# Attention outputs stored per batch in 4 KB pieces, and read back four heads at a time

### What is the reference?

```python
x = x + down(silu(gate(x)) * up(x))                  # each with its LoRA part
q, k = rope(rmsnorm(x @ Wq.T)), rope(rmsnorm(x @ Wk.T))
kc, vc = k_cache[block_table], v_cache[block_table]  # 512 cached keys a batch, 32 new ones
scores = einsum('bqhd,bkhd->bhqk', q, concat(kc, k)) * SCALE    # each key head for 4 q heads
probs = softmax(where(valid, scores, -1e30))
o = einsum('bhqk,bkhd->bqhd', probs, concat(vc, v))
out = x + einsum('bse,de->bsd', o.reshape(b, s, HQ * D), Wo)
```

### What was edited?

`oo` holds two batches instead of two tiles, and `o_s` is laid out by batch, then head, then token. The store is issued after every batch, behind that body's loads, with 128 pieces of 4 KB. In the last stage the loads bring four heads for half of the batches at a time, 1 MB in pieces of 512 bytes. The first of them waits for the stores of 30 batches, the second for all; the residual is loaded behind these two and added in the second head. The loop over heads is written out, and ScalarE and VectorE read a head in pieces of 32 elements.

```diff
-                def store_o(j, odd):
-
-                    sp.wait_ge(o_done, NU * (j + 1))
-                    sp.dma_start(o_s[:, :, bass.ds(P * j, P)], oo[:, odd, :, :]).then_inc(o_stored[odd], 16)
+                def store_o(b, i):
+
+                    sp.wait_ge(o_done, HK * (b + 1))
+                    nc.sync.sem_inc(o_seen, 1)
+                    sp.dma_start(o_s[:, bass.ds(b, 1), :].rearrange("d o x -> d (o x)"),
+                                 oo[:, i, :, :].rearrange("p n s -> p (n s)")).then_inc(o_stored[i], 16)
...
-                        if m == 1 and not first(j):
-                            store_o(j - 1, 1 - odd)
...
                         load_vn(b, 1)
+                        if m > 0 or not first(j):
+                            store_o(b - 1, (m + 1) % 2)
 
                 tiles(sp, body)
-                store_o(NT - 1, (NT - 1) % 2)
+                store_o(B - 1, (B - 1) % 2)
...
-                def copy_o(odd):
-                    def copy(j, k):
-                        u, i, m, h = NU * j + k, k % 2, k // HK, k % HK
-
-                        a.wait_ge(pv_done, u + 1)
-                        if k == 0:
-                            ge(a, o_stored[odd], 8 * (j - odd))
-                        nc.scalar.activation(oo[:, odd, REP * h:REP * (h + 1), S * m:S * (m + 1)],
-                                              pO[i][:, 0:QR].rearrange("p (r s) -> p r s", s=S), ACT.Copy).then_inc(o_done, 1)
-                    return copy
+                def copy_o(j, k):
+                    u, i, m, h = NU * j + k, k % 2, k // HK, k % HK
+
+                    a.wait_ge(pv_done, u + 1)
+                    if h == 0:
+                        ge(a, o_stored[m % 2], 16 * (HALF_BT * j + m // 2))
+                    nc.scalar.activation(oo[:, m % 2, REP * h:REP * (h + 1), :],
+                                         pO[i][:, 0:QR].rearrange("p (r s) -> p r s", s=S), ACT.Copy).then_inc(o_done, 1)
 
                 def body(j, odd, more):
                     for k in steps(more):
                         back(copy_t, j, k, COPY)
-                        back(copy_o(odd if k >= OUT else 1 - odd), j, k, OUT)
+                        back(copy_o, j, k, OUT)
...
-        on = sb("o_in", [P, 2, T])
+        on = sb("o_in", [P, 2, B, REP, S])
...
+        bh = B // 2
+        by_batch = lambda x: x.rearrange("p (b s) -> p b s", s=S)
...
             def _(sp):
-                def body(n, odd, i, last):
+                def load(c):
                     for h in range(2):
-                        ge(sp, ol_done, 2 * (n - 2) + h + 1)
-                        if h == 1 and isinstance(n, int) and n == 0:
+                        ge(sp, ol_done, 2 * REP * (c - 2) + 2 * (REP - 1) + h + 1)
+                        if c == 0:
                             for z in range(2):
-                                sp.wait_ge(o_stored[z], 16 * NT // 2)
-                        sp.dma_start(on[:, odd, half(h)], o_s[:, bass.ds(n, 1), half(h)].rearrange("d o t -> d (o t)"))\
-                            .then_inc(on_full[odd][h], 16)
-
-                sp.wait_ge(o_stored[0], 16 * NT // 2)
+                                sp.wait_ge(o_stored[z], 16 * (B // 2 - 1 if h == 0 else B // 2))
+                        sp.dma_start(on[:, c % 2, bh * h:bh * (h + 1)].rearrange("p b r s -> p b (r s)"),
+                                     o_s[:, bh * h:bh * (h + 1), REP * S * c:REP * S * (c + 1)])\
+                            .then_inc(on_full[c % 2][h], 16)
+
+                load(0)
                 sp.dma_start(res[:, :, :], x1_s[:, :, :]).then_inc(res_full, 16)
-                heads(sp, body)
+                for c in range(1, HK):
+                    load(c)
                 for t in range(NT):
...
+                def round_w(n):
                     ge(a, head_done, n - 1)
-                    nc.scalar.activation(wh[:, odd, :], woT[:, bass.ds(n, 1), :].rearrange("p o e -> p (o e)"), ACT.Copy)\
-                        .then_inc(wh_done, 1)
+                    nc.scalar.activation(wh[:, n % 2, :], woT[:, n, :], ACT.Copy).then_inc(wh_done, 1)
+
+                def round_o(n, h):
+                    c, r = n // REP, n % REP
+                    a.wait_ge(on_full[c % 2][h], 16 * (c // 2 + 1))
+                    nc.scalar.activation(by_batch(oh[:, n % 2, half(h)]), on[:, c % 2, bh * h:bh * (h + 1), r, :], ACT.Copy)\
+                        .then_inc(oh_done, 1)
+
+                for n in range(HQ):
+                    round_w(n)
                     for h in range(2):
-                        a.wait_ge(on_full[odd][h], 16 * i + 16)
-                        nc.scalar.activation(oh[:, odd, half(h)], on[:, odd, half(h)], ACT.Copy).then_inc(oh_done, 1)
-
-                heads(a, body)
+                        round_o(n, h)
...
+                def rest_o(n, h):
+                    c, r = n // REP, n % REP
+                    dve.wait_ge(oh_done, 2 * n + h + 1)
+                    nc.vector.tensor_tensor(by_batch(ol[:, n % 2, half(h)]), on[:, c % 2, bh * h:bh * (h + 1), r, :],
+                                            by_batch(oh[:, n % 2, half(h)].bitcast(F32)), ALU.subtract).then_inc(ol_done, 1)
...
+                for n in range(HQ):
+                    i, last = n % 2, n == HQ - 1
                     pe.wait_ge(wl_done, n + 1)
-                    opens = isinstance(n, int) and n == 0
                     for t in range(NT):
                         at = slice(P * t, P * (t + 1))
                         if t % (NT // 2) == 0:
                             pe.wait_ge(ol_done, 2 * n + t // (NT // 2) + 1)
-                        nc.tensor.matmul(acc[:, t, :], oh[:, odd, at], wh[:, odd, :], start=opens, stop=False)
-                        if opens:
+                        if n == 1 and t == 0:
+                            pe.wait_ge(res_full, 16)
+                        nc.tensor.matmul(acc[:, t, :], oh[:, i, at], wh[:, i, :], start=(n == 0), stop=False)
+                        if n == 1:
                             for k in range(KD):
                                 nc.tensor.matmul(acc[:, t, P * k:P * (k + 1)], res[:, k, at], ident[:, :], start=False,
                                                  stop=False, skip_group_check=True)
...
-            o_s=nc.dram_tensor("o_s", (P, HQ, T), F32).ap(),
+            o_s=nc.dram_tensor("o_s", (P, B, HQ * S), F32).ap(),
...
-            keep["oo"] = outputs.enter_context(nc.sbuf_tensor("oo", [P, 2, HQ, P], F32))
+            keep["oo"] = outputs.enter_context(nc.sbuf_tensor("oo", [P, 2, HQ, S], F32))
```

More of the change, by code:

```diff
@@ L1119, in attend @@
         ptn_hi, ptn_split = sem("ptn_hi"), sem("ptn_split")
-        pv_done, o_done = sem("pv_done"), sem("o_done")
+        pv_done, o_done, o_seen = sem("pv_done"), sem("o_done"), sem("o_seen")
         NU = BT * HK
@@ L1416, in body, with rest_w @@
+                for n in range(HQ):
+                    round_w(n)
                     for h in range(2):
-                        a.wait_ge(on_full[odd][h], 16 * i + 16)
-                        nc.scalar.activation(oh[:, odd, half(h)], on[:, odd, half(h)], ACT.Copy).then_inc(oh_done, 1)
-                heads(a, body)
+                        round_o(n, h)
             @block.vector
             def _(dve):
-                def body(n, odd, i, last):
+                def rest_w(n):
                     dve.wait_ge(wh_done, n + 1)
-                    nc.vector.tensor_tensor(wl[:, odd, :], woT[:, bass.ds(n, 1), :].rearrange("p o e -> p (o e)"),
-                                            wh[:, odd, :].bitcast(F32), ALU.subtract).then_inc(wl_done, 1)
+                    nc.vector.tensor_tensor(wl[:, n % 2, :], woT[:, n, :], wh[:, n % 2, :].bitcast(F32), ALU.subtract)\
+                        .then_inc(wl_done, 1)
@@ L1428, in body @@
+                def rest_o(n, h):
[4 more added lines that the diff above has]
+                for n in range(HQ):
+                    rest_w(n)
                     for h in range(2):
-                        dve.wait_ge(oh_done, 2 * n + h + 1)
@@ L1430, in body @@
-                        nc.vector.tensor_tensor(ol[:, odd, half(h)], on[:, odd, half(h)],
-                                                oh[:, odd, half(h)].bitcast(F32), ALU.subtract).then_inc(ol_done, 1)
-                heads(dve, body)
+                        rest_o(n, h)
                 for t in range(NT):
@@ L1451, in body @@
                                                  stop=False, skip_group_check=True)
-                        nc.tensor.matmul(acc[:, t, :], oh[:, odd, at], wl[:, odd, :], start=False, stop=False)
-                        mm = nc.tensor.matmul(acc[:, t, :], ol[:, odd, at], wh[:, odd, :], start=False, stop=last)
+                        nc.tensor.matmul(acc[:, t, :], oh[:, i, at], wl[:, i, :], start=False, stop=False)
+                        mm = nc.tensor.matmul(acc[:, t, :], ol[:, i, at], wh[:, i, :], start=False, stop=last)
                         if last:
```

(2 more changed lines are left out.)

### Where does the old version spend its time?

One profiled execution on the slowest core, in us unless ns is written; L12 is line 12 of the kernel. 1 busy time (PEld: TensorE's weight loads), 2 busy tenths in 40 slices (PEclk: granted clock), 3 DMA queues, 4 the chain that ended last, 5 costly groups with the idle time before them and its releaser, 6 DMA issues. The chain is left out here.

```text
span 1724.5 us, 30330 instructions
## 1 busy us (share of the span) xinstructions
PE 1587.2 (92%) x8798; PEld 1315.5 (76%) x8798; DVE 942.5 (55%) x2432; ACT 769.6 (45%) x2409; POOL 353.8 (21%) x413
## 2 busy tenths in 40 slices
PE   7799999998999999997998989898899989869999
PEld 6677776445777777886887888897888888758887
DVE  4211111514888888843766766676666767623333
ACT  2211111103555556643655655565565656523332
POOL 1100000002655566612111211111111112000000
PEclk9899999998999999998999999999999999979999
DMA  4300010003554555568788887979787978642333
GB/s 160 81 25 24 25 66 25 22 25 101 166 167 140 164 155 174 178 217 288 253 244 266 250 279 231 283 241 292 228 278 230 286 234 280 187 147 90 94 96 109
DMA packets 248032, 293.22 MB, mean 170 GB/s; under 512 B 29433, under 2 KB 185241, under 8 KB 247769
## 3 DMA queue, kind: packets, MB, share of 16 engines
q1 hardware_dynamic: 228776, 223.44, 42.4%
q0 software_dynamic: 18432, 67.12, 11.3%
q10 hardware_dynamic: 688, 1.07, 0.2%
HBM read 232.82 MB, written 58.72 MB: 169 GB/s over the span
## 5 line engine op out<-in xcount | busy, mean ns | idle before, releaser
L1320 PE MATMUL pS<-kg,qb 128*128 128x288 f32 (+1 forms) x1024 | 295.0, 412 | 60.9 <-DMA qb<-q_s 50.3
L1229 ACT ACTIVATE pr<-pr,nmax 128x544 f32<-128x544 f32 x256 | 192.1, 750 | 273.7 <-DVE nmax L1277 273.7
L1343 PEld LDWEIGHTS pO<-pT,vg 128*128 128x128 f32 x2048 | 277.0, 197 | 20.1 <-DMA vn<-v_s 4.5
L1343 PE MATMUL pO<-pT,vg 128*128 128x128 f32 x2048 | 279.1, 281 | 3.7 <-DMA vn<-v_s 3.6
L1277 DVE CUSTOM_DVE_ANT_0 pr<-pS,mask 128x544 f32<-128x544 f32 x256 | 185.4, 724 | 143.4 <-PE pS L1320 137.5
L1320 PEld LDWEIGHTS pS<-kg,qb 128*128 128x128 f32 x1024 | 182.8, 199 | 98.4 <-issue 47.4
L1045 PE MATMUL pp<-wTh_q,xh 128*128 (+1 forms) x384 | 161.2, 420 | 22.3 <-DVE kg L938 12.7
L976 POOL TENSOR_TENSOR kg<-kg,woT 128x256 f32<-128x256 f32 x160 | 151.4, 967 | 139.2 <-DVE kg L938 139.2
L1329 PE MATMUL pP<-ident,pr 128*128 128x128 f32 x1024 | 164.3, 284 | 0.0
L1047 PE MATMUL pp<-wTh_q,xl 128*128 (+1 forms) x384 | 151.6, 395 | 0.0
L1046 PE MATMUL pp<-wTl_q,xh 128*128 (+1 forms) x384 | 151.1, 394 | 0.0
(11 more groups left out here) (171 smaller groups left out, 2779.8 us busy)
## 6 DMA issues: line engine op xcount, KB each, us to landing
kg<-kc_s SPq DMA_DIRECT2D x512, 128.0 KB, 3.4
q_s<-qvo SPq DMA_DIRECT2D x64, 256.0 KB, 2.3
qb<-q_s SPq DMA_DIRECT2D x64, 256.0 KB, 5.6
o_s<-oo SPq DMA_DIRECT2D x8, 2048.0 KB, 14.2
o_in<-o_s SPq DMA_DIRECT2D x64, 256.0 KB, 2.7
vn<-v_s SPq DMA_DIRECT2D x192, 64.0 KB, 3.3
kn<-in_L_cond_k_cache_dram SPq DMA_DIRECT2D x16, 512.0 KB, 4.4
kc_s<-ko SPq DMA_DIRECT2D x16, 512.0 KB, 3.5
```

The source lines that it names most:

```text
L1229: nc.scalar.activation(pr[:, k % 4, 0:NKEY], pr[:, k % 4, 0:NKEY], ACT.Exp, bias=nmax[:, i:i + 1], scale=-1.0, accum_out=total[:, i:i + 1] ...
L1320: mm = nc.tensor.matmul(pS_keys[:, keys], qb[h // HH][:, h % HH, :], kg[m % 2][:, first_page:end_page, h, :], start=True, stop=True)
L1343: nc.tensor.matmul(out, vg[m % 2][:, c, HD * h:HD * (h + 1)], pT[:, i, P * c:P * (c + 1)], start=(c == 0), stop=False)
```

### What were the times without the change?

| | |
|---|---|
| time, median of 3 runs | 1723.39 us (1718.94 to 1723.71) |
| profiled execution, its own time | 1726.51 us |
| its span | 1724.5 us |
| TensorE busy in the span | 1587.2 us, 92% |
| 980 to 1070 us (attention): TensorE busy, granted clock, DMA share, GB/s | 80.41 of 90 us, 0.95, 0.83, 257 |
| 1521 to 1537 us (between the stages): the same | 0.12 of 16 us, 0.55, 0.96, 328 |
| 1600 to 1640 us (last stage): the same | 40.00 of 40 us, 1.00, 0.33, 103 |
| stores of `oo` | 8 of 2048 KB, median 14.2 us from issue to landing |

### What was predicted before the run?

The prediction took TensorE to bound the attention stage, idling there for loads. From 1723.4 us it took 21 us for that stage and 6 us for the gap before the last stage: 1696 us, 8 in 10 between 1678 and 1714.

### Did it help?

New time over old: 0.9732, so faster.

The changed kernel takes 1675.64 us (median of 4 runs, 1673.15 to 1677.33), the kernel before 1721.97 us in the same comparison: ratio 0.9732, with a 95% interval of 0.9711 to 0.9752.

A forecast was written before the change was run, and what follows sets the result against it.

The forecast's parts named there:

- The mechanism of the waits: Attention stage: a 2 MB store makes SyncE's next load issue in 6.28 us, delaying key loads; TensorE then waits 5.70 us.
- The 40 us put on them: Attention stage: seven stores at 5.7 us each cause 40 us of TensorE's 58.6 us of waits.
- The first term: Attention stage: 40 us of waits go, 0.8 us given back in each of 24 batches, 19 us; gain 21 us.
- The gap between the stages: Before the last stage: TensorE's 16.34 us wait shrinks to some 9 us, 7 us gained, 1 us perhaps given back.
- the later residual: Last stage, second head: the residual, loaded later, may give 1 us back.
- The way to a slower end: Attention stage: without engine slack, per-batch stores delay every key load 2 us, 62 us against 46 gained, about 1739 us; slower 0.05.

### Why the prediction had the direction right and the size wrong

**Main cause, shown.** A store of 4,096 pieces held up the loads queued behind it, the keys and the q of the next batch came late, and TensorE waited at the start of that batch. Seven stores inside the attention stage did this, for 39.0 us of waiting; the matmuls, at the lower clock behind such waits, took some 14 us more. With 4 KB pieces but still 2 MB at a time the stage fell from 722.7 to 686.0 us, with 512 byte pieces but 0.5 MB at a time to 681.5 us; with both changes it is 680.2 us. With 0.5 MB in 4,096 pieces of 128 bytes the hold came back after nearly every batch, and the stage took 760.2 us. So it is the number of pieces in one store that matters here, not its bytes or the size of a piece alone. The time that a store takes of the DMA engines does not explain it either: the 128 byte store took 4.0 us of all 16 engines, the harmless one of 2 MB in 4 KB pieces 5.1 us.

**The mechanism of the waits: right, but for what came last.** The prediction read the 6.28 us that the load behind a store took to issue as the cause of the wait of 5.70 us one batch later. With the change that load issues in 0.35 us, the key pages are out after 13.1 us instead of 18.7 us, and the seven waits are gone. The 40 us put on them, from one wait that was looked at, were 39.0 us. The prediction also held that late key pages fit the wait as well as q, after which it is named. The keys did come late, but in all seven waits the half of q that stands behind them in the queue landed last, 0.9 to 1.1 us after the last key page.

**The first term mis-sized: what is given back.** The prediction put 0.8 us on each of the 24 batches that now carry a store and had none, 19 us, because the DMA engines were 0.83 busy; no figure of the trace gave the 0.8 us. The waits fell by 28.8 us instead of 39.0 us, so 10.2 us came back. With no store in the stage at all it took 671.1 us, 9.1 us less than the 680.2 us with the change: some 0.3 us for each of 31 stores. Its waits were still 28.0 us against 33.4 us, so only about half of the 10.2 us came from the stores. A mean busy share of 0.83 did not show the room in the slot where the store was put.

**The second term was missing: the clock.** The prediction counted the wait alone, 5.7 us a store. Behind such a wait the granted clock was at its lower level for some 5 us, then 1.00. With most long waits gone, the same score, value and transpose matmuls took 14.7 us less busy time (7.4 + 4.4 + 2.9 us; 13.9 us with overlaps counted once). This is most of the gain that was not forecast: the stage was forecast at 40 - 19 = 21 us, and measured it is 39.0 - 10.2 + 14.7 = 43.5 us by these figures and 42.5 us by its start and end.

**The gap between the stages: slightly under.** 6 us were forecast, 7 from the shorter loads and 1 given back by the later residual. The wait of TensorE fell from 16.34 to 8.09 us, 8.25 us, and the residual cost nothing.

**The way to a slower end did not come.** Engines without slack, 2 us on every key load, would have cost 62 us; the stores cost some 9 us in the whole stage.

**Another queue, and larger stores.** With the old store moved to ScalarE's queue, SyncE's loads were still held up (3.71 us instead of mostly 1.3 us for the new values), and only 15.9 us of the 42.5 us came. The Trainium skill, "DMA: Bandwidth & Descriptors", section "Issuing engines are not separate DMA queues", says that DMAs started from different engines run on the same 16 DMA engines, and that starting them from several engines saves only the time to initiate, usually small beside the DMA itself. The trace fits the shared engines. On the time to initiate it agrees for 57 of the 64 q loads of the kernel before (at most 0.50 us); the seven behind a store of 4,096 pieces took 3.57 to 7.61 us. The Trainium skill, "DMA: Bandwidth & Descriptors", section "Rules for kernel authors", asks for at least 1 MiB per DMA for the highest bandwidth. Here stores of 0.5 MB in the same 512 byte pieces left the stage 41.2 us shorter than stores of 2 MB (681.5 against 722.7 us): what counted was how late the loads behind them came.

**What stays open.** Why many pieces hold up the issue of later loads, on another queue too, and from which number on: no store between 1,024 pieces (at most 0.81 us to issue the next q load) and 4,096 (up to 7.61 us) was tried. Loads show the same sign. The changed kernel's last stage loads 1 MB in 2,048 pieces of 512 bytes; the fourth such load, close behind three others and the residual, took 7.33 us to issue, and those later, in pairs, at most 1.48 us. With pieces of 8 KB none took over 0.45 us. TensorE waited for none of these issues.

### What carries over to other kernels?

Count the pieces of a store that shares the DMA engines with loads on the critical path, and look at how long the load behind it takes to issue: here 0.35 us was free, and 6 us became a wait one batch later. Fewer pieces in one store cured it, by larger pieces or by smaller stores of the same pieces, and one of the two was enough; a smaller store with as many pieces did not. When a long wait of TensorE goes away, count the matmuls at the lower clock behind it as well; here that added over a third to the seven waits themselves (14.7 us beside 39.0 us).

### What was not expected of the hardware?

A store of 0.5 MB in 4,096 pieces of 128 bytes held up the next load about as long (up to 6.81 us) as one of 2 MB in 4,096 pieces of 512 bytes (up to 7.61 us). A store issued from another engine's queue still slowed SyncE's issue, to 3.71 us for three loads that mostly take 1.3 us. And 1,024 pieces of 512 bytes per batch were as cheap as 128 pieces of 4 KB (681.5 and 680.2 us).
